# Graph attention: the first norms and the turning of the rows are moved into the second collecting stage, and the last stage follows without a barrier

### What is the reference?

```python
for l in range(2):
    q, k, v = x @ Wq[l] + bq[l], x @ Wk[l] + bk[l], x @ Wv[l] + bv[l]      # 2500 nodes x 512, 8 heads of 64
    a = (q[dst] * k[src]).sum(-1) / 8                                      # 40000 edges, sorted by dst
    e = exp(a - segment_max(a)[dst]);  alpha = e / (segment_sum(e)[dst] + 1e-16)
    agg = segment_sum(alpha * v[src])
    x = agg + (x @ Ws[l] + bs[l]) + enc
x = layer_norm(x, ln_g, ln_b)                       # the first norm
x = relu(x @ W1 + b1) @ W2 + b2 + x                 # 512 -> 1024 -> 512
x = layer_norm(x, ln_g, ln_b)                       # the second
return layernorm(enc + x + enc)                     # the third
```

### What does the change do?

`finish` is replaced by `last_stage`, which is programmed within layer 1's `soften_collect`, in the same block, with no barrier between. While layer 1 collects, each block is put together on VectorE (`assemble`), its moments are taken there, ScalarE normalises it, TensorE turns it, ScalarE applies gain and shift to the turned rows, and both parts of the turned rows are written to DRAM (`xt_d`), the normal rows too (`y_d`). The last stage loads them back by groups, in the order in which the blocks end. The rings: `n_sums` goes from 3 to 2, and value rows of layer 1 use 8 slots after the first 20 steps in place of 16. W1 is loaded and split during the collecting, W2 is loaded there and split at its end. GpSimd multiplies the residual by the gain and adds the biases. The last block (19) is turned behind two rounds of the first group's W1 products.

```diff
@@ soften_collect, layer 1 @@
-        n_sums = 2 if more else 3
+        n_sums = 2
+        ring = V_RING if more else HALF
...
@@ sync @@
+                    def norms_in(half, turn, times=None):
+                        ...
+                        store_xt(half - (READY + 2), turn % 2)
+                        store_n(half - (READY + 1))
+                        load_skip(half - (READY - 1))
...
+                    for half in range(16, HALVES):
+                        norms_in(half, half)
+                        if half < 16 + GB:
+                            mlp.load_turned(sp, half - 16)
+                    ...
+                    mlp.sync(sp)
@@ tensor @@
+                        if turns[h] and s % HALF == (5 if more else 2):
+                            turn(2 * it + h - READY - (not more))
...
-                    with pe.Fori(0, LOOPS) as it:
-                        body(it, (False, False), (False, False))
-                    body(LOOPS, (False,), (False,), LAST_STEPS)
+                    body(0, (False, False), (False, False))
+                    body(1, (False, True), (False, False))
+                    with pe.Fori(2, LOOPS) as it:
+                        body(it, (True, True), (False, False))
+                    body(LOOPS, (True,), (False,), LAST_STEPS)
+                    turn(BLOCKS - 2)
+                    mlp.tensor(pe, lambda: turn(BLOCKS - 1))
@@ vector @@
+                def moments(j, part):
+                    if part == 0:
+                        dve.wait_ge(x_ready, j + 1)
+                        v.bn_stats(y_stats[:], x[:]).then_inc(y_steps, 1)
+                    else:
+                        v.bn_aggr(mean_var[:], y_stats[:]).then_inc(var_known, 1)
+                def inverse_root(j):
+                    dve.wait_ge(std_known, j + 1)
+                    v.reciprocal(y_scale[:, 1:2], y_scale[:, 0:1]).then_inc(root_known, 1)
+                    dve.wait_ge(root_known, j + 1)
+                    v.scalar_tensor_tensor(y_scale[:, 2:3], mean_var[:, 0:1], -1.0, y_scale[:, 1:2], ALU.mult, ALU.mult
+                                           ).then_inc(scale_known, 1)
...
+                        if lows[h] and at == 6:
+                            low_part(2 * it + h - (READY + 1), (h + READY + 1) % 2)
                         if blocks[h]:
                             j = 2 * it + h - READY
                             ... # assemble(j, own, 0..2) at 1, 2, 3
+                            if not more and at in (4, 5):
+                                moments(j, at - 4)
+                            if not more and at == 7:
+                                inverse_root(j)
...
-                    with dve.Fori(2, LOOPS) as it:
-                        body(it, (False, False), False)
-                    body(LOOPS, (False,), False, LAST_STEPS)
+                    with dve.Fori(2, LOOPS) as it:
+                        body(it, (True, True), False, BODY, (True, True))
+                    body(LOOPS, (True,), False, LAST_STEPS)
+                    j = BLOCKS - 1
+                    low_part(j - 2, 1)
+                    inverse_root(j - 1)
+                    ... # assemble, moments of block 19
+                    low_part(j - 1, 0)
+                    inverse_root(j)
+                    low_part(j, 1)
+                    mlp.vector(dve)
@@ scalar @@
+                def normalise(j):
+                    act.wait_ge(scale_known, j + 1)
+                    wait_from(act, x_turned, j)
+                    wait_from(act, n_stored, 16 * j)
+                    nc.scalar.activation(n_rows[:], x[:], ACT.Identity, bias=y_scale[:, 2:3], scale=y_scale[:, 1:2]).then_inc(n_ready, 1)
+                def gain_and_shift(j):
+                    act.wait_ge(x_turned, j + 1)
+                    for c in range(KC):
+                        at = xt_ps[:, c * P:(c + 1) * P]
+                        last = nc.scalar.activation(at, at, ACT.Identity, bias=columns[:, 1, c:c + 1], scale=columns[:, 0, c:c + 1])
+                    last.then_inc(gained, 1)
@@ last_stage @@
+        def residual(g):
+            at = y[:, g % 2]
+            pool.wait_ge(y_in[g % 2], 16 * GB * (g // 2 + 1))
+            nc.gpsimd.tensor_tensor(at, at, across(gain), ALU.mult).then_inc(y_steps, 1)
+            pool.wait_ge(y_steps, 2 + g)
+            nc.gpsimd.tensor_tensor(at, at, across(b2), ALU.add).then_inc(y_ready, 1)
+        ... # h_low, twice_enc as before
+    def tensor(pe, turn_last):
+        def hidden(g):
+            if g == 0:
+                pe.wait_ge(*c.w1_split)
+            pe.wait_ge(c.yt_in[g % 2], 16 * 2 * GB * (g // 2 + 1))
+            for f in range(FC):
+                n = FC * g + f
+                if n == 2:
+                    turn_last()
+                if n >= 2:
+                    pe.wait_ge(h_taken, 2 * (n - 1))
+                split_product(...).then_inc(h_product, 1)
+        for g in range(GROUPS):
+            hidden(g)
+            if g == 0:
+                pe.wait_ge(*c.all_added)
+            for i in range(GB):
+                result(g, i)
@@ graph_attention @@
-        finish(nc, k)
```

More of the change, by code:

```diff
@@ L77 @@
 PER_STEP = -(-OUTS * SIDE // HALF)
+GB = 4
+GROUPS = BLOCKS // GB
+GN = GB * P
+ZS = 4
 BIG = 1e30
@@ L1213, in soften_collect @@
         rows = k.v_ring
+        if not more:
+            with ExitStack() as early:
+                k.h = [early.enter_context(nc.sbuf_tensor(f"mlp_h_{part}", [P, FC, GN], F32R)) for part in ("hi", "lo")]
         seeds = [ph.sb(f"seeds{i}", [1, HEADS, CHUNKS]) for i in range(2)]
@@ L1246, in soften_collect @@
             bias_rows = (k.bq, k.bv, k.bs, k.bk)
+        else:
+            of_order, place_19 = [ph.sb(f"of_order{i}", [1, BLOCKS]) for i in range(3)], ph.sb("place_19", [1, 1])
+            order_mod = ph.sb("order_mod", [1, BLOCKS], I32)
+            y_stats, mean_var, y_scale = ph.sb("y_stats", [P, 6]), ph.sb("mean_var", [P, 2]), ph.sb("y_scale", [P, 3])
+            columns, b1 = ph.sb("columns", [P, 2, KC]), ph.sb("b1", [P, FC])
+            z_small = [ph.sb(n, [P, 2, w]) for n, w in (("z_stats", 6), ("z_mean_var", 2), ("z_scale", 2))]
+            w2_raw = ph.sb("w2_raw", [P, FC, C])
+            w1_raw = w2_raw[:, 0:KC].rearrange("p f n -> p (f n)").rearrange("p (i n) -> p i n", n=HID)
+            xt = ph.sb("xt", [P, 2, 2, KC, P], F32R)
+            x, skip, n_rows = ph.sb("x", [P, C]), ph.sb("skip", [P, C]), ph.sb("n_rows", [P, C])
+            slots = lambda i: rows[:, 4 * i:4 * (i + 1)].rearrange("p s t n -> p (s t n)").bitcast(F32R)
+            w2, w1 = ([slots(2 * m + i).rearrange("p (c n) -> p c n", n=n) for i in range(2)] for m, n in ((0, C), (1, HID)))
+            yt_first = k.wq
+        flat_xt = lambda u, part: xt[:, u, part].rearrange("p c n -> p (c n)")
         banks = ph.ps("banks", [P, 8, 512])
@@ L1267, in soften_collect @@
         iota_ps = banks[:, 7, 512 - P:512]
+        inv_ps = banks[:, 7, 2 * HALF * TPS * HEADS:2 * HALF * TPS * HEADS + HEADS]
         sorted_out, turned, minus_known = ph.sem("sorted_out"), ph.sem("turned"), ph.sem("minus_known")
@@ L1289, in soften_collect @@
             rows_in, rows_high, rows_split, rows_put = (ph.sem(n) for n in ("rows_in", "rows_high", "rows_split", "rows_put"))
-            skip_in, x_steps, x_ready, x_turned = (ph.sem(n) for n in ("skip_in", "x_steps", "x_ready", "x_turned"))
-            hi_ready, lo_ready, product, k_taken = (ph.sem(n) for n in ("hi_ready", "lo_ready", "product", "k_taken"))
-            xt_stored, k_stored = ([ph.sem(f"{n}{u}") for u in range(2)] for n in ("xt_stored", "k_stored"))
+            product, k_taken = ph.sem("product"), ph.sem("k_taken")
+            k_stored = [ph.sem(f"k_stored{u}") for u in range(2)]
+        else:
+            raw_in, w2_in = [ph.sem("raw_in0"), ph.sem("raw_in1")], ph.sem("w2_in")
+            w_hi, w_lo, columns_in = ph.sem("w_hi"), ph.sem("w_lo"), ph.sem("columns_in")
+            order_steps, order_known = ph.sem("order_steps"), ph.sem("order_known")
+            y_steps, var_known, std_known = ph.sem("y_steps"), ph.sem("var_known"), ph.sem("std_known")
+            root_known, scale_known = ph.sem("root_known"), ph.sem("scale_known")
+            n_ready, n_stored, gained = ph.sem("n_ready"), ph.sem("n_stored"), ph.sem("gained")
+            yt_in = [ph.sem("yt_in0"), ph.sem("yt_in1")]
+        skip_in, x_steps, x_ready, x_turned = (ph.sem(n) for n in ("skip_in", "x_steps", "x_ready", "x_turned"))
+        hi_ready, lo_ready = ph.sem("hi_ready"), ph.sem("lo_ready")
+        xt_stored = [ph.sem(f"xt_stored{u}") for u in range(2)]
         LOOPS = STEPS // BODY
@@ L1300, in slot_of, with use_of, weighed_by @@
         def slot_of(n, first):
-            return n % V_RING if first and n < V_RING else (n - HEAD) % V_RING
+            return n % V_RING if first and n < V_RING else (n - HEAD) % ring
+        def use_of(s, times):
+            return times if more else 2 * times - 3 + (s + HEAD) // HALF
```

(159 more changed lines are left out.)

628 lines of the change are left out of this document (261 added, 367 removed).

### What did one profiled run look like?

One profiled execution on the slowest core, in us unless ns is written; L12 is line 12 of the kernel. 1 busy time (PEld: TensorE's weight loads), 2 busy tenths in 40 slices (PEclk: granted clock), 3 DMA queues, 4 the chain that ended last, 5 costly groups with the idle time before them and its releaser, 6 DMA issues. The chain is left out here.

```text
span 2136.3 us, 32390 instructions
## 1 busy us (share of the span) xinstructions
PE 1830.2 (86%) x7461; PEld 1390.7 (65%) x7462; DVE 1846.3 (86%) x2236; ACT 836.2 (39%) x2140; POOL 1445.9 (68%) x1428
## 2 busy tenths in 40 slices
PE   6778899999479999997899999975998878689997
PEld 5656666666367777875666666653885656477776
DVE  7659999999899999984999999997997777778994
ACT  3223333333365555551333333323665544232222
POOL 2157777777767777774777777777777777476553
PEclk9989999999699999998999999996999999889999
DMA  7578888888778888886888988887777777621211
GB/s 276 186 273 283 288 293 278 284 286 275 242 211 259 263 263 268 268 261 215 268 290 265 298 276 280 288 269 216 211 209 211 211 210 210 212 101 60 69 40 48
DMA packets 194710, 492.06 MB, mean 230 GB/s; under 512 B 36555, under 2 KB 57931, under 8 KB 194646
## 3 DMA queue, kind: packets, MB, share of 16 engines
q0 software_dynamic: 106624, 349.00, 53.3%
q1 hardware_dynamic: 85142, 137.07, 18.5%
q10 hardware_dynamic: 2880, 5.24, 0.8%
HBM read 431.21 MB, written 59.66 MB: 230 GB/s over the span
## 5 line engine op out<-in xcount | busy, mean ns | idle before, releaser
L846 POOL DMA_INDIRECT all_work<-k_rows,all_work x664 | 630.9, 950 | 219.6 <-issue 189.0
L846 POOL DMA_INDIRECT v_ring<-v_rows,coll_index x624 | 605.8, 971 | 199.7 <-issue 181.5
L1525 PE MATMUL coll_banks<-coll_ev,coll_hot 128*128 128x260 f32 x2656 | 644.4, 392 | 78.1 <-DVE all_work L1642 33.0
L1525 PEld LDWEIGHTS coll_banks<-coll_ev,coll_hot 128*128 128x128 f32 x2656 | 496.7, 192 | 205.7 <-DVE coll_ev L1628 76.7
L1055 PE MATMUL score_q_ps<-score_q,score_hot 128*128 x1328 | 393.2, 420 | 88.8 <-DVE score_q L1095 56.0
L1628 DVE TENSOR_TENSOR coll_ev<-v_ring,coll_banks 128x1024 f32<-128x1024 f32 x328 | 398.2, 1214 | 68.2 <-DMA v_ring<-v_rows,coll_index 65.4
L1083 DVE TENSOR_TENSOR all_work<-score_q_ps,all_work 128x1024 f32<-128x1024 f32 x332 | 404.7, 1221 | 39.3 <-PE score_q_ps L1055 19.5
L1088 DVE TENSOR_REDUCE graph_edge<-all_work 128x1024 f32 (+1 forms) x332 | 398.0, 1209 | 0.0
L1055 PEld LDWEIGHTS score_q_ps<-score_q,score_hot 128*128 128x128 f32 x1328 | 256.2, 199 | 184.3 <-issue 133.2
L1162 ACT ACTIVATE score_hot<-score_local,all_iota_col 128x512 fp32r<-128x512 uint8 x166 | 120.0, 723 | 584.5 <-DVE all_work L1083 548.3
L1786 ACT ACTIVATE coll_hot<-all_iota_row,coll_local_now 128x128 f32<-128x128 f32 x640 | 204.5, 390 | 291.1 <-PE coll_banks L1525 290.4
(11 more groups left out here) (317 smaller groups left out, 2321.3 us busy)
## 6 DMA issues: line engine op xcount, KB each, us to landing
score_xt<-x_turned SPq DMA_DIRECT2D x42, 512.0 KB, 6.3
all_work<-k_rows,all_work POOLq DMA_INDIRECT x664, 4.7
score_local<-local_dst SPq DMA_DIRECT2D x166, 64.0 KB, 5.8
x_turned<-keys_xt SPq DMA_DIRECT2D x20, 512.0 KB, 4.3
score_skip<-in_x SPq DMA_DIRECT2D x40, 256.0 KB, 4.7
v_rows<-score_v_out SPq DMA_DIRECT2D x40, 256.0 KB, 5.2
skip_rows<-score_skip SPq DMA_DIRECT2D x40, 256.0 KB, 3.8
x_turned<-coll_xt SPq DMA_DIRECT2D x20, 512.0 KB, 4.4
```

What stands on the lines that cost most here:

```text
L846: nc.gpsimd.indirect_dma_start(rows(HALF * turn + s, first)[:, t, :], None, table, at).then_inc(arrived(HALF * turn + s, first), 16)
L1525: last = nc.tensor.matmul(sums[sum_slots[u]][:, part, :], m, ev[:, s % EVS, t, part * AGG // 2:(part + 1) * AGG // 2], start=s == 0 or t = ...
```

### What were the times without the change?

| what | value |
|---|---|
| median of 3 runs | 2138.07 us (2137.81 to 2139.34) |
| profiled execution | 2138.13 us, span 2136.3 us |
| PE, PEld busy | 1830.2 us (86%), 1390.7 us (65%) |
| DVE busy | 1846.3 us (86%) |
| ACT busy | 836.2 us (39%) |
| POOL busy | 1445.9 us (68%) |
| issues of value row gathers (L846, into `v_ring`) | x624, 605.8 us |

### What was predicted before the run?

The prediction took GpSimd's gather issues to bound layer 1's collecting, with a serial stretch behind it. From 2138.1 us it took 35 gained and added 23 for a later collecting: 2126 us, range 2110 to 2144.

### What happened to the run time?

The edit cost 1.1% of the run time.

The changed kernel takes 2161.88 us (2160.47 to 2162.80, 6 runs) against 2137.94 us (2133.78 to 2139.49, 6 runs): a ratio of 1.0113, with an interval of 1.0100 to 1.0126. It is slower by 24 us. Its profiled execution took 2157.07 us, with a span of 2155.2 us; that is 4.8 us under its median, and the spans of the two traces differ by 18.9 us.

A forecast was written before the change was run, and what follows sets the result against it.

The forecast's parts named there:

- nearly all of the 23.4 us between the collecting and the first W1 product go: Serial stretch 1856.97 to 1880.40 us (skip rows, first group's norm and turning, W1 split): goes, except 4 us for block 18.
- TensorE needs 22.4 + 22.0 us for a group: Last stage's products: 222 us for five groups, 228 with stalls, where 243.6 were taken; 15.5 us less.
- 6 us of stalls: Last stage: allowance for TensorE's stalls on top of 222 us, the last block's turning included.
- VectorE gets 76 + 5 us of work in the collecting: Layer 1's collecting: 3.8 us per block, 76 us for 20 blocks, plus 5 us for W1's low part.
- its idle time takes in 60: Layer 1's collecting: VectorE's idle time, some 60 us over the stage, takes in most of its added work.
- 21 us are left: Layer 1's collecting: VectorE's added work that its idle time does not take in, 21 us.
- the ring of 8 slots for value rows: Layer 1's collecting: GpSimd gives up its early lead, but mostly beside VectorE's delay; 2 us added.
- The two banks for TensorE's sums: Layer 1's collecting: waits on two sum banks, named only in the slower case, with no separate size.
- the way named for a slower kernel: Collecting: chained small operations and waits on ScalarE and sum banks stall VectorE; 45 us later, 2148 us; chance of slower 0.17.
- 23 were forecast: Layer 1's collecting: ends 23 us later through VectorE's added work and the ring of 8.

### Why was the prediction wrong?

The forecast was 2126 us, 12 us less than before, in a range of 2110 to 2144; the kernel takes 2161.88 us, 24 us more than before. Of the 36 us by which it missed, about 24 lie in the last stage and 12 in the collecting.

The main cause is in the last stage, which should have fallen from 244 to 228 us and took 253. GpSimd's four operations of 2048 columns per group (gain and biases on the residual, twice the input, shift) run while VectorE normalises the group's first two blocks, and VectorE's instructions with two operands in SBUF stand still for them: a pair takes 7.9 us beside them and 1.4 us alone. The next pair's sums are then taken late, ScalarE, in the order of its program, waits for their variance ahead of the first ReLU of the next group, and TensorE waits for that ReLU (17.8 us in five waits). GpSimd has hardly more to do in this stage than before (busy for 145.7 us where it was 142.6); what changed is what lies beside it. In all TensorE stands still for 21.8 us, and its products take 230.8 us where they take 221.9 without these waits, as it runs slowly for a while behind each. With these four operations on 8 of 512 columns the products take 222.7 us with their waits, and the kernel 2132.45 us. With the full operations put back on a tile that VectorE never reads, the kernel takes 2172.29 us. So it is their running beside VectorE that costs, and not the waiting for their results. That is 29 us, more than the 24 us that the change lost: without it the changed kernel takes 0.25% less than the kernel before. That kernel keeps its own GpSimd work in full, though, and was not run with narrow operations, so the 0.25% are no fair price of the rest of the change.

The Trainium skill, "SBUF — State Buffer", section "Who interferes with whom", states that a VectorE instruction with two SBUF inputs contends with a GpSimd instruction that reads SBUF, and that the ports which the two share are an exclusive lock. The trace agrees: the pair takes 7.9 against 1.4 us and ends with GpSimd's operation, while the addition of a PSUM and an SBUF operand keeps its 0.69 us.

Step by step:

- Forecast: nearly all of the 23.4 us between the collecting and the first W1 product go, and 4 us stay. Right: 23.4 became 3.6 us.
- Forecast: TensorE needs 22.4 + 22.0 us for a group, 222 us for five, and 6 us of stalls, so 228 us. This step failed, at its 6 us. The 222 us are right (222.7 without the contention), but the forecast took the turning of rows and the norms on VectorE as all that held TensorE up, and did not ask how VectorE and GpSimd share their time there. The stalls and the slow stretches behind them were 30 us, not 6. The trace of before had the sign of it: an instruction of the first norms (128x512, two tensor operands in SBUF) takes 0.74 to 5.1 us there, 2.1 in the mean:

```profile
L2064 DVE SCALAR_TENSOR_TENSOR mlp_y<-mlp_y,mlp_y_scale,mlp_shift x20: 736/1762/5099, 1869.7 to 2063.4; 128x512 f32<-128x512 f32 x20
```

- Forecast: VectorE gets 76 + 5 us of work in the collecting, its idle time takes in 60, and 21 us are left. Right in size, by luck. With 16 slots in the ring of value rows and three sum banks the collecting is 23 us longer than before. But VectorE's busy time there rose by 58 us (308.4 to 366.0) and not by 81, and its idle time took in 35 of them and not 60 (65.9 to 31.1 us). The two errors cancel.
- Forecast: the ring of 8 slots for value rows, in place of 16, costs 2 us. Mis-sized: it costs 6 us of the stage here (409.8 against 403.4 us with 16 slots; the medians of the whole kernel differ by 2.9), and alone, in the kernel before, 17 us. GpSimd's two early pauses were 20.8 and 4.5 us; most of that is hidden behind the other engines' delays.
- The two banks for TensorE's sums, in place of three, stood only in the way named for a slower kernel, and not in the sum: they cost another 6 us of the stage. Together 35.5 us were lost in the collecting where 23 were forecast.
- That way, a collecting 45 us longer by waits on ScalarE and the sum banks and a time of 2148 us, had the right sign. Such waits are there: TensorE waits 29.9 us for ScalarE in the collecting, where it waited 6.5, and VectorE 30.1 us for TensorE's sums. But the stage grew by 35.5 us, of which the banks are 6, and how much the waits on ScalarE cost stays open. The larger miss, a last stage that gives nothing back, is not in it.

What stays open: the 29 us were taken away by making the operations narrow. Moving them to another time, or to ScalarE, was not tried. Nor was the sum of all three repairs, or the 23 us of the collecting split between VectorE's load and the waits on ScalarE.

### What carries over to other kernels?

When work is moved to GpSimd, or left there while everything around it becomes denser, look at which VectorE instructions will run beside it. Here those with two SBUF operands did not end before GpSimd's instruction did, and that hurt because TensorE's next matmuls hung on them. To tell such contention from a dependence, keep the long instruction and point it at a tile that nobody reads. And what a shorter ring costs depends on what else holds the stage up: 17 us where the ring's engine was the limit, 6 us where others were late too. So measure it in the kernel before as well.

### What did the runs show of the hardware?

GpSimd's and VectorE's interference is selective. The groups of VectorE in the last stage (busy, mean ns | idle before), first the changed kernel, then the one with GpSimd's narrow operations:

```profile
L1398 DVE SCALAR_TENSOR_TENSOR coll_xt<-coll_xt,coll_z_mean_var,graph_edge 128x512 f32<-128x512 f32 x20 | 42.2, 2148 | 0.3
L1371 DVE BATCH_NORM_STATS2 coll_z_stats<-coll_xt 128x6 f32<-128x512 f32 x40 | 27.3, 683 | 0.7
L1403 DVE SCALAR_TENSOR_TENSOR coll_xt<-coll_xt,coll_z_scale,all_work 128x512 f32<-128x512 f32 x20 | 26.6, 1371 | 0.0
L1384 DVE TENSOR_TENSOR coll_xt<-coll_banks,all_work 128x512 f32<-128x512 f32 x20 | 13.7, 683 | 107.3 <-PE coll_banks L1492 84.6 <-POOL all_work L1324 22.7
```

```profile
L1373 DVE BATCH_NORM_STATS2 coll_z_stats<-coll_xt 128x6 f32<-128x512 f32 x40 | 27.4, 684 | 0.7
L1405 DVE SCALAR_TENSOR_TENSOR coll_xt<-coll_xt,coll_z_scale,all_work 128x512 f32<-128x512 f32 x20 | 18.2, 954 | 0.0
L1400 DVE SCALAR_TENSOR_TENSOR coll_xt<-coll_xt,coll_z_mean_var,graph_edge 128x512 f32<-128x512 f32 x20 | 14.1, 749 | 0.3
L1386 DVE TENSOR_TENSOR coll_xt<-coll_banks,all_work 128x512 f32<-128x512 f32 x20 | 13.8, 690 | 113.4 <-PE coll_banks L1494 113.4
```

The statistics (one input) and the addition of a PSUM and an SBUF operand do not change; the two-operand instruction from SBUF goes from 0.75 to 2.15 us. One tensor operand is no safe mark: in the kernel with the long operations on a tile of their own, a pair of VectorE's TENSOR_SCALAR instructions (128x512, one tensor in SBUF) took 6.32 us beside them, and 1.00 us elsewhere.

A short wait of TensorE costs more than itself. Windows of the changed kernel around the waits of 8.1 and 2.9 us (us, PE, PEld, DVE, ACT, POOL, PEclk, DMA share, GB/s):

```profile
1948.00:1957.00 9.00, 0.89 (x4) 0.53 (x3) 8.00 (x18) 2.42 (x6) 0.60 (x1) 0.69 0.15 58
1957.00:1961.00 4.00, 4.00 (x11) 3.13 (x10) 3.97 (x5) 0.48 (x1) 2.65 (x2) 0.50 0.00 0
1961.00:1970.00 9.00, 9.00 (x40) 7.41 (x39) 1.95 (x6) 3.98 (x7) 3.86 (x3) 0.97 0.47 148
...
2054.00:2058.00 4.00, 3.65 (x10) 2.94 (x11) 4.00 (x4) 1.45 (x3) 3.25 (x2) 0.60 0.00 0
```

Behind either wait the granted clock is 0.50 to 0.60, the lower of its two levels (1.2 of 2.4 GHz) for most of 4 us, and 10 or 11 products are done there instead of some 18 at full clock (40 in 9 us). The 72 products behind a wait take 18.2 to 19.0 us. With the narrow operations, and no wait ahead, 96 of them take 21.8 to 22.4 us. By an estimate from these that is 16.3 to 16.8 us for 72, so 1.4 to 2.7 us are lost each time on top of the wait.
